# Row statistics of the first node pass as totals on VectorE and squares on ScalarE, with its groups dealt out anew over the sort passes

**Profile.** One profiled execution on the slowest core, in us unless ns is written; L12 is line 12 of the kernel. 1 busy time (PEld: TensorE's weight loads), 2 busy tenths in 40 slices (PEclk: granted clock), 3 DMA queues, 4 the chain that ended last, 5 costly groups with the idle time before them and its releaser, 6 DMA issues. The chain is left out here.

```text
span 6444.1 us, 85587 instructions
## 1 busy us (share of the span) xinstructions
PE 4316.1 (67%) x17854; PEld 2819.5 (44%) x17854; DVE 4661.4 (72%) x15966; ACT 2955.8 (46%) x7609; POOL 4279.6 (66%) x3928
## 2 busy tenths in 40 slices
PE   5579675338888856573222388888667777488886
PEld 3357453216666645452111255555444444244443
DVE  8878776766776767794333388888778888587776
ACT  1246364323333335463222277777634444344443
POOL 3767365647777767576888645555577777577775
PEclk8789897559999978896565577777755555588886
DMA  2542446985444448465666467777644444233332
GB/s 74 146 82 68 73 134 178 317 228 154 134 134 136 123 140 245 132 179 153 144 143 139 108 255 264 273 265 267 254 146 133 140 132 133 71 113 108 108 106 66
DMA packets 762249, 998.57 MB, mean 155 GB/s; under 512 B 353701, under 2 KB 561775, under 8 KB 749436
## 3 DMA queue, kind: packets, MB, share of 16 engines
q1 hardware_dynamic: 581916, 647.65, 32.1%
q0 software_dynamic: 180064, 348.06, 19.7%
HBM read 571.34 MB, written 480.27 MB: 163 GB/s over the span
## 5 line engine op out<-in xcount | busy, mean ns | idle before, releaser
L1601 PE MATMUL l_acc<-l_x,l_same 128*128 128x256 f32 x1200 | 416.8, 508 | 579.8 <-DMA l_x<-h_rows,l_at 485.5
L1935 PE MATMUL n_prod<-wg,n_xT 128*128 128x264 f32 x1568 | 642.7, 549 | 0.0
L1860 POOL TENSOR_SCALAR n_h<-n_rec 128x1024 f32<-128x1024 f32 x98 | 277.0, 2826 | 509.0 <-ACT n_rec L1884 509.0
L1601 PEld LDWEIGHTS l_acc<-l_x,l_same 128*128 128x128 f32 x1200 | 293.6, 257 | 677.9 <-DMA l_x<-h_rows,l_at 269.2
L1526 POOL DMA_INDIRECT l_x<-h_rows,l_at x400 | 445.7, 1114 | 131.2 <-issue 117.6
L760 PE MATMUL so_rank<-so_hot,ltri 128*128 128x256 bf16 x800 | 268.9, 336 | 342.9 <-DVE so_hot L658 337.4
L552 DVE BATCH_NORM_STATS2 n_stats<-n_x 128x6 f32<-128x256 f32 x1176 | 412.8, 413 | 45.3 <-DMA n_x<-a_rows 36.4
L1935 PEld LDWEIGHTS n_prod<-wg,n_xT 128*128 128x128 f32 x1568 | 362.3, 255 | 118.3 <-issue 35.8
L1536 POOL DMA_INDIRECT a_rows<-l_h,l_at_last x200 | 321.1, 1605 | 61.0 <-issue 60.0
L1689 DVE SCALAR_TENSOR_TENSOR l_square<-l_total 128x256 f32<-128x256 f32 x600 | 219.9, 421 | 194.2 <-ACT l_total L1647 194.2
L1647 ACT ACTIVATE l_total<-l_acc 128x1024 f32<-128x1024 f32 x150 | 152.9, 1020 | 436.4 <-PE l_acc L1601 435.7
(11 more groups left out here) (451 smaller groups left out, 14318.3 us busy)
## 6 DMA issues: line engine op xcount, KB each, us to landing
x_rows<-n_rec SPq DMA_DIRECT2D x98, 1056.0 KB
h_rows<-l_h SPq DMA_DIRECT2D x100, 512.0 KB
l_old<-h_rows SPq DMA_DIRECT2D x100, 512.0 KB
n_x<-x_in SPq DMA_DIRECT2D x98, 512.0 KB
a_rows<-n_y SPq DMA_DIRECT2D x98, 512.0 KB, 5.0
n_x<-a_rows SPq DMA_DIRECT2D x98, 512.0 KB
x_rows<-n_x SPq DMA_DIRECT2D x98, 512.0 KB
out<-n_y SPq DMA_DIRECT2D x98, 512.0 KB
```

The lines of the kernel that those rows point to most:

```text
L1601: last = pe.matmul(acc[:, t.slot(accs), k, :], same[:, t.slot(4), k, :], x[:, t.slot(4), k, :], start=True, stop=True)
L1860: pool.tensor_scalar(h[:, u, :, :], rec[:, t.slot(6), :, HALF:HALF + D], 0.0, None, ALU.max).then_inc(s("relu"), 1)
L1935: last = pe.matmul(prod[:, k, 0:HALF], xT[:, u, f, k * P:(k + 1) * P], c.wg[:, f, :], start=False, stop=(f == 1))
```

**Timings so far.**

| | before |
|---|---|
| median of 3 runs | 6429.88 us (6424.52 to 6432.95) |
| the profiled execution, its time | 6445.83 us |
| its span in the profile | 6444.1 us |
| PE, VectorE, ScalarE, GpSimd busy | 4316.1, 4661.4, 2955.8, 4279.6 us |
| the node pass in the trace, first and last bias sum | 98.3 and 1388.4 us |
| VectorE's read of an accumulated total (line 709) | 82 ns |
| ScalarE's square of 128x256 f32 into bf16 (line 2103), and its read of the total | 404 and 186 ns |

**Computes.**

```python
def _layernorm(x, axis=-1, eps=1e-05):
    m = jnp.mean(x, axis=axis, keepdims=True)
    v = jnp.var(x, axis=axis, keepdims=True)
    return (x - m) / jnp.sqrt(v + eps)
...
        msg = h[src] * W
        agg = jax.ops.segment_sum(msg, dst, num_segments=x.shape[0])
        out = agg @ w2.T + b2
        out = ssp(out) @ w3.T + b3
        return out
...
    x = _layernorm(x + _L0_gnn_ref(x, edge_index, edge_weight, edge_attr_64, ...), axis=-1)
```

**Modification.** The bias sum of a group becomes four `scalar_tensor_tensor` (one for each 128 rows), which also accumulate the row totals. One small VectorE operation makes the negative mean of them. ScalarE takes the squares of `x - mean` with an accumulated total, and its logarithm and exponential give the scale. `bn_stats` and `bn_aggr` are gone from this pass. The groups are dealt out 34 (one in every turn), 25 (every second turn) and 39 (every turn) over d0, s1 and d1, where they were 25 (every second turn), 25 (every second turn) and 48 (every turn).

```diff
-    def statistics(self, dve, t):
-        s, c = self.s, self.c
+    def sums(self, dve, t):
+        s, c, u = self.s, self.c, t.slot(2)
         x = self.x[:, t.slot(4), :, :]
         dve.wait_ge(self.loaded[t.slot(4)], 16 * (t.turn(4) + 1))
-        dve.tensor_tensor(x, x, over_tiles(c.c0[:, :]), ALU.add).then_inc(s("shifted"), 1)
-        dve.wait_ge(s("shifted"), t.g + 1)
         if not t.early(2):
-            dve.wait_ge(s("x_shift"), t.g - 1)
-        row_stats(dve, self.x[:, t.slot(4)], self.stats[:, t.slot(2)], self.mv[:, t.slot(2)], s, "x", t.g)
+            dve.wait_ge(s("shift"), t.g - 1)
+        for k in range(K4):
+            last = dve.scalar_tensor_tensor(out=x[:, k, :], in0=x[:, k, :], scalar=1.0, in1=c.c0[:, :], op0=ALU.mult, op1=ALU.add,
+                                            accum_out=self.total[:, u, k:k + 1])
+        last.then_inc(s("summed"), 1)
+        dve.wait_ge(s("summed"), t.g + 1)
+        dve.tensor_scalar(self.below[:, u, :], self.total[:, u, :], -1.0 / D, None, ALU.mult).then_inc(s("mean"), 1)
...
     def scale(self, act, t):
-        row_scale(act, self.c, self.mv[:, t.slot(2)], self.rs[:, t.slot(2), :], self.s, "x", t.g, self.c.consts[:, 1:2])
+        s, u = self.s, t.slot(2)
+        act.wait_ge(s("mean"), t.g + 1)
...
+        for k in range(K4):
+            last = act.activation(self.square[:, k, :], self.x[:, t.slot(4), k, :], ACT.Square, bias=self.below[:, u, k:k + 1],
+                                  accum_out=self.spread[:, u, k:k + 1])
+        last.then_inc(s("squared"), 1)
+        act.wait_ge(s("squared"), t.g + 1)
...
+        act.activation(self.rs[:, u, :], self.spread[:, u, :], ACT.Ln, bias=self.c.consts[:, 0:1], scale=1.0 / D).then_inc(s("log"), 1)
+        act.wait_ge(s("log"), t.g + 1)
+        act.activation(self.rs[:, u, :], self.rs[:, u, :], ACT.Exp, bias=self.c.consts[:, 1:2], scale=-0.5).then_inc(s("scale"), 1)
...
-        nodes = {d0: (25, 2, 0), s1: (25, 2, 25), d1: (NG - 50, 1, 50)}
+        nodes = {d0: (34, 1, 0), s1: (25, 2, 34), d1: (NG - 59, 1, 59)}
...
-                      node(p, 2, lambda t: n1.shift_rows(dve, t)) + node(p, 1, lambda t: n1.statistics(dve, t)))
+                      node(p, 2, lambda t: n1.shift_rows(dve, t)) + node(p, 1, lambda t: n1.sums(dve, t)))
```

More of the change, by code:

```diff
@@ L893, in __init__ @@
         self.x, self.y = sb("x", [P, 4, K4, D]), sb("y", [P, 4, K4, D])
-        self.stats, self.mv, self.rs = (sb(m, [P, 2, K4] + w) for m, w in (("stats", [6]), ("mv", [2]), ("rs", [])))
-        self.off = sb("off", [P, 2, K4])
+        self.square = sb("square", [P, K4, D], BF16)
+        self.total, self.below, self.spread, self.rs, self.off = (sb(m, [P, 2, K4]) for m in ("total", "below", "spread", "rs", "off"))
         self.loaded, self.stored = ([s(f"{m}{u}") for u in range(4)] for m in ("loaded", "stored"))
@@ L919, in shift_rows @@
+        dve.wait_ge(s("summed"), t.g + 1)
+        dve.tensor_scalar(self.below[:, u, :], self.total[:, u, :], -1.0 / D, None, ALU.mult).then_inc(s("mean"), 1)
     def shift_rows(self, dve, t):
+        u = t.slot(2)
         if not t.early(2):
             dve.wait_ge(self.s("y_done"), t.g - 1)
-        row_shift(dve, self.off[:, t.slot(2), :], self.mv[:, t.slot(2)], self.rs[:, t.slot(2), :], self.s, "x", t.g)
+        dve.wait_ge(self.s("scale"), t.g + 1)
+        dve.tensor_tensor(self.off[:, u, :], self.below[:, u, :], self.rs[:, u, :], ALU.mult).then_inc(self.s("shift"), 1)
@@ L924, in scale @@
     def scale(self, act, t):
-        row_scale(act, self.c, self.mv[:, t.slot(2)], self.rs[:, t.slot(2), :], self.s, "x", t.g, self.c.consts[:, 1:2])
+        s, u = self.s, t.slot(2)
+        act.wait_ge(s("mean"), t.g + 1)
+        if not t.early(1):
+            act.wait_ge(s("squared"), t.g)
+        act.sem_inc(s("held"), 1)
+        for k in range(K4):
+            last = act.activation(self.square[:, k, :], self.x[:, t.slot(4), k, :], ACT.Square, bias=self.below[:, u, k:k + 1],
+                                  accum_out=self.spread[:, u, k:k + 1])
@@ L927, in apply @@
+        last.then_inc(s("squared"), 1)
+        act.wait_ge(s("squared"), t.g + 1)
+        if not t.early(2):
+            act.wait_ge(s("y_done"), t.g - 1)
+        act.activation(self.rs[:, u, :], self.spread[:, u, :], ACT.Ln, bias=self.c.consts[:, 0:1], scale=1.0 / D).then_inc(s("log"), 1)
+        act.wait_ge(s("log"), t.g + 1)
+        act.activation(self.rs[:, u, :], self.rs[:, u, :], ACT.Exp, bias=self.c.consts[:, 1:2], scale=-0.5).then_inc(s("scale"), 1)
     def apply(self, act, t):
@@ L930, in apply @@
             act.wait_ge(self.stored[v], 16 * t.turn(4))
-        row_apply_act(act, self.y[:, v], self.x[:, v], self.off[:, u], self.rs[:, u], self.s, "x", t.g, "y_done")
+        act.wait_ge(self.s("shift"), t.g + 1)
+        for k in range(K4):
+            last = act.activation(self.y[:, v, k, :], self.x[:, v, k, :], ACT.Identity, bias=self.off[:, u, k:k + 1],
+                                  scale=self.rs[:, u, k:k + 1])
+        last.then_inc(self.s("y_done"), 1)
 class Shared:
```

**Forecast.** It took the passes as bound differently: the last by transfers, the source pass by VectorE waiting for ScalarE's softplus. 6430 - 17 + 9 + 35 gave 6457 us, taken as 6452, range 6418 to 6478.

**After the run.** Run time stayed within half a per cent, up by 0.38%.

| | before | after |
|---|---|---|
| median of 9 runs each | 6423.27 us (6405.51 to 6432.95) | 6445.52 us (6425.85 to 6455.8) |
| ratio, 95% interval | | 1.0038 [1.0022, 1.0054] |
| span of the profiled execution | 6444.1 us | 6443.3 us |
| VectorE busy | 4661.4 us | 4544.5 us |
| ScalarE busy | 2955.8 us | 3150.9 us |

A forecast was written before the change was run, and what follows sets the result against it.

The forecast's parts named there:

- The cost on each engine: For each group of nodes, VectorE saves about 1.1 us and ScalarE gains four squares, 2.3 us.
- The source pass: Second pass over source keys: ScalarE's squares lengthen VectorE's wait for softplus; a pair of turns 12.8 to 14.2 us, +35 us.
- The last pass: Bound by transfers; nine groups fewer, so nine turns fall from 6.7 us to 5.1 us: 15 to 20 us saved.
- The first pass: First pass over destination keys: 34 turns with a group at 5.65 us, 16 at 5.1; 9 us lost.
- The sum: Whole kernel: 6430 - 17 + 9 + 35 is 6457 us, taken as 6452 because some squares may fit into present waits.
- The strongest way to the other side: Softplus absorbs most squares in slack, source pass stays even, last pass gives back 30 us: 6408 us; faster given 0.17.

**Why the prediction was right in its total, and where its terms were off.**

The prediction put the changed kernel at 6452 us, 22 us above the 6430 measured then. It came to 6445.52 us beside 6423.27, 22 us above. The main cause is the one that the prediction named. In the second pass over the source keys ScalarE also computes a softplus that VectorE waits for, and the squares of the node pass stand ahead of it in ScalarE's fixed order. This pass grew from 317.1 to 359.6 us between its first and last indirect transfer. With the old statistics put back in this pass alone it took 318.0 us, and the kernel 6413.19 us. With softplus merely moved ahead of the squares and the root (the logarithm and exponential behind them) in ScalarE's order it took 322.6 us, and the kernel 6417.99 us. So it is the place of this work, and only to about 5 us its amount.

Point by point:

- **The cost on each engine.** Predicted: VectorE saves 1.1 us a group, ScalarE gains 2.3 us. Measured: VectorE went from 3.17 to 2.16 us a group, and ScalarE's four squares with their reads took 2.1 us from the first start to the last read's end in the source pass. Right in kind and nearly in size.
- **The source pass.** Predicted +35 us, a pair of turns from 12.8 to 14.2 us. Measured +42.5 us; a pair went from 317.1 / 25 = 12.7 us to 359.6 / 25 = 14.4 us, with VectorE's wait for softplus growing from 60.4 to 119.7 us in all. The mechanism was right and the term 7 us too small. The sum left out TensorE, through which the loop runs back to ScalarE: its mean granted clock in this pass fell from 0.92 to 0.85, and eight filter products behind a wait took 3.40 us where they take 1.99 us at full clock. How much of the 7 us is owed to that is open.
- **The last pass.** Predicted -17 us, all of it from nine groups fewer, since the transfers were said to bound this pass (nine turns at 1.6 us less are 14 us, not the 15 to 20 it gave). This step was wrong. Measured -29.7 us. The new statistics with the old dealing took 16.4 us off this pass, and the new dealing with the old statistics took 11.3 us. A turn with nodes went from 6.67 to 6.25 us with the new statistics under either dealing. A DMA share of 0.93 at 318 GB/s, beside a VectorE busy for four fifths of the time, was not a bound by the transfers alone: with VectorE's work a group shorter, 343 GB/s went through. That each turn held a piece that hung on VectorE is the likely reading; VectorE also waited for loads in both kernels.
- **The first pass.** Predicted +9 us. Measured -0.3 us for 34 groups. The step that failed is the price of a turn with nodes, put at 5.65 us: 2.2 us for the group and 3.45 us for VectorE's other work. For the 3.45 no row was given; by the busy time of the pass the other work is (220.1 - 34 x 2.16) / 50 = 2.9 us a turn. While it has nodes this pass issued 37 to 39 transfers in 50 us, 5.3 us a turn, and up to 40 when they are done. With the old statistics the new dealing cost it 37 us.
- **The sum.** The terms made +27 us, taken down to +22. The last pass came out 13 us and the first 9 us better than forecast, the second source pass 7 us worse, and the start of the phase, the first source pass and the gaps between passes added 4 us, for which there was no term: 17 us in the sort phase. Behind it the unchanged code took 18 us less in the changed kernel's trace than in the one of before, so single traces do not say where the remaining 5 us of the timed 22 lie. The 22 is itself loose: the interval is 14 to 35 us, and in 19 later runs the kernel before had a median of 6433.14 us, 12 us below the changed one. That the total agreed to the microsecond is luck; the misses largely cancelled.

The strongest way to the other side had two halves. That softplus would absorb the squares in slack failed with the order as written and nearly held with the order turned round. That the last pass would give back 30 us came true: 29.7 us.

The page on trace analysis of the Trainium skill ("Perfetto Trace Analysis", Optimizing Scalar/DVE Operations) says that offloading to ScalarE may make sense where VectorE is saturated. The passes without softplus agree: 16.4 and 10.5 us came off the last and the first with the statistics alone. The source pass does not, although ScalarE was only about 70% busy there: the piece was added to the chain that VectorE waited for.

**What to carry to other kernels.**

Before work is moved to an engine with idle time, look at what that engine owes to others in the same turn, and put the new work behind it in its order. Here the same instructions (squares and root) made the pass 42 us longer ahead of the softplus and 6 us longer behind it. And where transfers and an engine are both near their limit, price a change of the engine's work in that stage as well: at a DMA share of 0.93 the new statistics still took 0.4 us off a turn.

**What the runs showed that was not expected.**

- The last pass moved 343 GB/s in 150 us of its middle after the change and 318 GB/s before it, at DMA shares of 0.95 and 0.93, so the share alone did not tell how much room was left.
- An unchanged later pass took 993 us with the dealing alone and 976 us with the statistics alone, beside 963 us before and 959 us after. What in the earlier phase decides this was not found; each is one trace, and that of 993 us is from the slowest of its four runs.
